# A graph layer with global attention on one core: normalised Q kept in two fp16 parts, V scaled by one power of two and rounded to fp16 parts, Q turned by fp16 products

## The chip, the core and the metric

The kernel runs on one core of one Trainium2 chip. The metric is the device time of one execution in microseconds. The core's engines work side by side, each on its own queue of instructions: TensorE (PE) for matrix products, VectorE (DVE), ScalarE (ACT), GpSimd (POOL), which here mostly issues gathers, and SyncE (SP), which issues plain DMAs.

## The reference

6250 nodes with 512 features each, and 106,250 directed edges (both directions of 50,000, and a loop for each node, src and dst sorted by dst):

```python
Q = relu(x @ Wq + bq)
V = x @ Wv + bv
# _former
Q = relu(layer_norm(Q, 1.0, 0.0))
H = sum(Q, axis=1, keepdims=True) ** 2
m = (max(H) - min(H)) * 2
H = pi / (2.0 * m) * H
cosQ, sinQ = Q * cos(H), Q * sin(H)
out = cosQ @ (cosQ.T @ V) + sinQ @ (sinQ.T @ V)
norm = cosQ @ sum(cosQ, axis=0)[:, None] + sinQ @ sum(sinQ, axis=0)[:, None] + 1e-10
former = out / norm
# _gcn: deg = edges into a node, dinv = rsqrt(deg)
gcn = segment_sum((x @ Wg)[src] * (dinv[src] * dinv[dst])[:, None], dst) + bg
out = relu(layer_norm(former + gcn + V, gamma, beta))
result = layernorm(x + out)
```

## The kernel before

The nodes are 49 tiles of 128 rows (the last has 106). A float32 matrix product is made of three products of rounded parts: hi by hi, hi by lo, lo by hi. The helper `products` issues them (L1260, L1261, L1262) for each block of 128 of the inner dimension, four blocks to a tile. The parts of x, of the weights and of the sweeps are in fp32r, a four-byte rounded type.

**Table, until about 345 us.** PE computes x @ Wg for each tile, and a histogram of the edges gives the degrees. ACT and DVE pack each row of the table `scaled_g` as a pair of fp16 halves with a power of two as its scale (L605, L845). The last 12 tiles (FUSED) have their V and Q made here as well, beside the table (`beside_g`, `keep_beside_g`). SP stores the table.

**Chunks, from about 345 us to the end.** Each tile of destination nodes has 18 chunks of 128 edges (PER_TILE), and a few tiles have one more. For each chunk POOL issues a gather of 128 table rows into one of 9 buffers (L541), DVE writes a one-hot matrix with the scales (L1022), and PE multiplies it with the fp16 hi and lo halves of the rows (L1381, L1383). A gather waits until PE has read the buffer of nine chunks earlier. A chunk is one step `q`, and beside the chunks each engine's code goes through the same steps and does the dense work that a table of step numbers puts there (`in_flight(begin, tiles, q)`). The engines meet only by semaphores, and each takes its own instructions strictly in order:

- QV, steps -18 to 206: V and Q of the other 37 tiles, six steps a tile, 24 products a tile. DVE adds the biases (`v_keep`, `q_bias`) and takes mean and variance (`q_variance`, `q_factors`); ACT rectifies, normalises Q in place in `nodes` and sums its rows (`q_rectify`, `q_root`, `q_normalise`, L632), and stores V to DRAM (`v_store`).
- Angles, steps 207 (ANGLES) to 213: DVE finds maximum and minimum of H (`spread_extremes`), PE turns them (`turn_extremes`), DVE makes the factor (`scale_angles`, L1069 to L1074), PE spreads it to all partitions (`spread_factor`, L1434), DVE reduces the angles (`reduce_angles`), ACT takes sine and cosine and rounds them into `cs`, DVE splits them (`split_angles`). PE can't start the sweeps before.
- Cosine sweep, steps 214 to 376, ten steps for three tiles: cosQ.T @ V, and the column sums of cosQ and sinQ (L1446, L1449). For each tile SP loads V, ACT rounds Q into `f_hi` (L694) and V times the cosine into `v_hi` (L696, `m_round`), DVE makes the rests `f_lo` (L1101) and `v_lo` (L1102, `m_split`), and PE does 12 products (`m_products`).
- Sine sweep, steps 383 to 529, three steps for a tile: the same with the sine, without the column sums.
- Output, from step 536, seven steps for a tile: PE turns a tile of Q by four float32 transposes (`o_turn`, L1306), ACT and DVE split it, PE does 24 products with the two moments and eight small ones for the norm (L1501, L1502), and DVE and ACT make both layer norms.

Of the kernel before, what the change touches and what calls it, by code (L numbers as in the profile page):

```python
# [19 lines left out]
BIG = 4096.0  # L20
PAIR = 520
# [8 lines left out]
def done(n):  # L30
    return n + (1 + LEAD)
# [6 lines left out]
def build_layer(nc, x, src, dst, Wq, bq, Wv, bv, Wg, bg, gamma, beta, out):  # L38
# [45 lines left out]
    with ctx:  # L84
# [15 lines left out]
        pairs = sb("pairs", [P, PAIRS, PAIR], F32)  # L100
        operands = sb("operands", [P, 8, D], F32R)
# [12 lines left out]
        ident_r = sb("ident_r", [P, P], F32R)  # L114
# [8 lines left out]
        zeros_r = sb("zeros_r", [P, P], F32R)  # L123
# [7 lines left out]
        cs = sb("cs", [P, TILES, 4], F32R)  # L131
# [11 lines left out]
        ln_eps = small[:, 15:16]  # L143

# [87 lines left out]
        for name in (  # L232
# [7 lines left out]
            "q_kept", "angle_ready", "cos_sin_ready", "m_summed", "m_hi", "moment_ready",  # L240
# [66 lines left out]

        def late(t, at):

            return at - 2 - at // 3 if t == QV_TILES - 1 and at > 4 else at  # L310

        def m_parts(g):

            slot = g % 4
            return [operands[:, 4 * slot + n, :] if slot < 2 else weights[:, slot, n, :] for n in range(4)]

        def m_values(g):
            return stage[:, g % 4, :] if g % 4 < 2 else pairs[:, g % 4 - 1, 0:D]
# [15 lines left out]
        def _(sp):  # L334
# [85 lines left out]
            def combine_load(seq):  # L420

                sp.wait_ge(s["combined_stored"], seq * 16)
                sp.dma_start(combine[:, :], dram_rows(values, seq, P)).then_inc(s["combine_loaded"], 16)
# [54 lines left out]
        def _(pool):  # L478
# [53 lines left out]
            def gather_tile(seq, surplus):  # L532
# [3 lines left out]
                for k in range(PER_TILE):  # L536
# [7 lines left out]
                    ).then_inc(landed[k % RING], 16)  # L544
                with pool.If(surplus > 0):
# [23 lines left out]
        def _(act):  # L569
            for name in ("g_x_hi", "g_kept", "stairs_ready", "q_rect", "q_root",  # L570
                         "q_kept", "m_hi", "o_hi", "o_root1", "o_root2", "o_scaled2"):
# [24 lines left out]
            def square(n):  # L596
                act.wait_ge(s["g_kept"], done(n))
                act.wait_ge(s["squared"], n)
                act.activation(squares_out, tile_of(nodes, n), ACT.Square, accum_out=column(row_square, n))\
# [18 lines left out]

            def q_rectify(t):
# [9 lines left out]
            def q_normalise(t):  # L629
                q, st = q_tile(t), stats[:, nth(t) % 3, :]  # L630
                act.wait_ge(s["q_scaled"], done(nth(t)))
                act.activation(q, q, ACT.Relu, scale=st[:, 3:4], bias=st[:, 4:5],  # L632
                               accum_out=column(row_sum, t)).then_inc(s["q_kept"], 1)

            def beside_g(u):
                if QV_TILES <= u - 1 < TILES:
                    v_store(u - 1)
                    q_rectify(u - 1)
# [7 lines left out]
            for t in range(0, TILES):  # L646
# [25 lines left out]
                for n in range(squares_until(t - 1), squares_until(t)):  # L672
                    square(n)
# [14 lines left out]
            def m_round(g):  # L688

                f_hi, _, v_hi, _ = m_parts(g)  # L690
                t, sweep = g % TILES, g // TILES

                act.wait_ge(s["m_summed"], freed(g, 4))
                act.copy(f_hi, q_tile(t))  # L694
# [891 lines left out]
```

## Time and profile before

| | us |
|---|---|
| median of 3 runs (1610.14 to 1615.76) | 1612.27 |
| the profiled execution | 1614.02 |
| its span, first to last instruction | 1612.2 |

| engine | busy us | share | instructions |
|---|---|---|---|
| PE, matmuls | 1516.8 | 94% | 7715 |
| PE, weight loads | 1025.0 | 64% | 7715 |
| DVE | 1090.6 | 68% | 3259 |
| ACT | 623.9 | 39% | 1419 |
| POOL | 921.8 | 57% | 1026 |

The chain that ended last is 72% PE and 12% DVE. The mean granted TensorE clock is 0.984 of full speed. Matmuls are pipelined and the profile models their ends, so what a matmul costs is read from start to start. POOL's share is of 1612 us, though it starts only at about 335 us, and its busy time leaves out about 0.3 us of issuing ahead of each gather.

### The profile page before, as it was taken

How to read it: one execution, taken by the hardware profiler on the slowest of the kernel's cores; microseconds unless marked ns; L12 is line 12 of the kernel's file. 1: busy time of each engine (PE TensorE's matmuls, PEld its weight loads, DVE VectorE, ACT ScalarE, POOL GpSimd, SP SyncE). 2: the span in 40 equal slices, each digit the busy share in tenths (PEclk: the TensorE clock that was granted, in tenths of full speed). 3: DMA queues.
4: the chain of work that ended last, by engine and by line, in shares of the span. 5: the costliest groups of instructions: out<-in, count | busy, mean ns of one | idle time of the engine just before them, and what ended most of it. 6: DMA issues, size and time to landing. Idle time of an engine off the chain costs nothing.

```text
span 1612.2 us, 24721 instructions
## 1 busy us (share of the span) xinstructions
PE 1516.8 (94%) x7715; PEld 1025.0 (64%) x7715; DVE 1090.6 (68%) x3259; ACT 623.9 (39%) x1419; POOL 921.8 (57%) x1026
## 2 busy tenths in 40 slices
PE   4788899999999998999998999998999999999994
PEld 3566678766666664656565666665777777677763
DVE  6899756745556556655556565556878877878784
ACT  5999876631222223222222333222333333333332
POOL 0000000047677676777776777776777777777772
PEclk9999999999999998999999999999999999999998
DMA  6344444489999998888887888888999999999894
GB/s 230 138 155 160 169 146 148 167 274 316 323 319 316 326 319 273 285 281 281 265 275 245 279 278 278 286 271 287 290 295 310 305 309 285 312 294 307 287 304 129
DMA packets 172756, 423.86 MB, mean 263 GB/s; under 512 B 24142, under 2 KB 25802, under 8 KB 172616
## 3 DMA queue, kind: packets, MB, share of 16 engines
q0 software_dynamic: 71120, 236.74, 46.9%
q1 hardware_dynamic: 79980, 146.16, 26.3%
q10 hardware_dynamic: 21516, 39.29, 6.4%
q8 instruction: 64, 1.05, 0.3%
q14 instruction: 76, 0.62, 0.1%
HBM read 351.42 MB, written 70.67 MB: 262 GB/s over the span
## 4 chain that ended last, share of the span: by engine, by line
PE 72%; DVE 12%; DMA 5%; ACT 5%; issue 3%; POOL 2%; SPq 0%; POOLq 0%; ACTq 0%; DVEq 0%
PE bank L1260 15%; PE bank L1261 15%; PE bank L1262 15%; PE bank L1381 12%; PE bank L1383 11%; DVE stage L928 3%; DMA scaled_g<-pairs 2%; DVE stage L924 2%; PE bank L1306 2%; POOL gathered L541 2%; DVE operands L937 2%; ACT pairs L605 1%; DMA gathered<-scaled_g,index_slots 1%; PE bank L1502 1%; ACT operands L590 1%
## 5 line engine op out<-in xcount | busy, mean ns | idle before, releaser
L541 POOL DMA_INDIRECT gathered<-scaled_g,index_slots x882 | 882.4, 1000 | 318.2 <-issue 187.5
L1022 DVE TENSOR_SCALAR one_hot<-iota_bf,dst_in_tile,gathered 128x128 bf16<-128x128 bf16 x882 | 268.8, 328 | 305.6 <-DMA gathered<-scaled_g,index_slots 282.6
L1260 PE MATMUL bank<-weights,operands 128*128 128x512 f32 x784 | 396.3, 505 | 7.6 <-DVE stage L944 5.8
L1381 PE MATMUL bank<-gathered,one_hot 128*128 128x512 f16 x882 | 346.8, 393 | 22.0 <-DVE one_hot L1022 21.9
L1383 PE MATMUL bank<-gathered,one_hot 128*128 128x512 f16 x882 | 339.1, 384 | 0.0
L1261 PE MATMUL bank<-weights,operands 128*128 128x512 f32 x784 | 312.0, 398 | 0.0
L1262 PE MATMUL bank<-weights,operands 128*128 128x512 f32 x784 | 311.0, 397 | 0.0
L1381 PEld LDWEIGHTS bank<-gathered,one_hot 128*128 128x128 bf16 x882 | 85.3, 97 | 209.9 <-issue 134.4
L526 POOL COPY dst_slots<-dst_cols 128x18 f32 x49 | 12.5, 255 | 334.6 <-issue 332.1
L1260 PEld LDWEIGHTS bank<-weights,operands 128*128 128x128 f32 x784 | 149.3, 190 | 71.9 <-DVE stage L944 8.1
L1262 PEld LDWEIGHTS bank<-weights,operands 128*128 128x128 f32 x784 | 148.3, 189 | 36.4
L1261 PEld LDWEIGHTS bank<-weights,operands 128*128 128x128 f32 x784 | 149.6, 191 | 22.4
L712 ACT ACTIVATE operands<-stage,stats 128x512 fp32r<-128x512 f32 x98 | 70.9, 724 | 221.6 <-DVE stats L1150 219.2
L611 ACT ACTIVATE stage<-iota_bf,combine 128x128 bf16<-128x128 bf16 x372 | 115.8, 391 | 8.2 <-DVE combine L817 6.3
L1260 PE MATMUL bank<-operands 128*128 128x512 f32 (+1 forms) x200 | 101.1, 506 | 0.0
L1383 PEld LDWEIGHTS bank<-gathered,one_hot 128*128 128x128 bf16 x882 | 88.4, 100 | 14.8 <-issue 3.9
L1260 PE MATMUL bank<-weights 128*128 128x512 f32 x192 | 97.1, 506 | 0.0
L694 ACT CAST operands<-nodes 128x512 fp32r<-128x512 f32 x50 | 30.9, 618 | 152.1 <-PE bank L1262 127.6
L632 ACT ACTIVATE nodes<-nodes,stats 128x512 f32<-128x512 f32 x49 | 39.8, 812 | 121.0 <-DVE stats L965 121.0
L694 ACT CAST weights<-nodes 128x512 fp32r<-128x512 f32 x48 | 29.7, 619 | 146.2 <-PE bank L1262 116.3
L1260 PE MATMUL bank<-gathered,operands 128*128 128x512 f32 (+1 forms) x196 | 84.7, 432 | 0.0
L928 DVE TENSOR_SCALAR stage<-iota_bf,nodes 128x128 bf16<-128x128 bf16 x465 | 83.4, 247 | 0.0
(233 smaller groups left out, 2501.6 us busy)
## 6 DMA issues: line engine op xcount, KB each, us to landing
stage<-in_x SPq DMA_DIRECT2D x96, 256.0 KB, 4.0
turned_x<-operands SPq DMA_DIRECT2D x37, 512.0 KB, 3.0
operands<-turned_x SPq DMA_DIRECT2D x37, 512.0 KB, 6.2
gathered<-scaled_g,index_slots POOLq DMA_INDIRECT x882, 5.0
stage<-values SPq DMA_DIRECT2D x50, 256.0 KB, 5.3
scaled_g<-pairs SPq DMA_DIRECT2D x49, 260.0 KB, 2.0
pairs<-scaled_g SPq DMA_DIRECT2D x49, 260.0 KB, 4.5
values<-stage ACTq DMA_DIRECT2D x49, 256.0 KB, 4.3
```

Source lines behind the costliest of these rows:

```text
L541: pool.indirect_dma_start(out=plain(row_ring[k % RING]), out_offset=None, in_=table, in_offset=bass.IndirectOffsetOnAxis(ap=index_slots[:, ...
L611: last = act.activation(mod_hot[b % 2][:, HOTS + n, :], iota_bf[:, :], ACT.Sign, bias=column(stair_edge, b * STAIRS + n))
L632: act.activation(q, q, ACT.Relu, scale=st[:, 3:4], bias=st[:, 4:5], accum_out=column(row_sum, t)).then_inc(s["q_kept"], 1)
L694: act.copy(f_hi, q_tile(t))
L712: act.activation(operands[:, 5 + n % 2, :], stage[:, 2 + j, :], ACT.Square, bias=st[:, 1:2], accum_out=st[:, 2:3]).then_inc(s[f"o_squared{ ...
L928: last = dve.tensor_scalar(mod_hot[half][:, c, :], iota_bf[:, :], column(dst_mod, c0 + c), None, ALU.is_equal)
L1022: dve.tensor_scalar(one_hot[:, k % HOT, :], iota_bf[:, :], column(dst_in_tile, seq % 2 * PER_TILE + k), scale_of(row), ALU.is_equal, ALU.m ...
L1260: pe.matmul(out_ap, a_hi, b_hi, start=start and n == 0, stop=False, skip_group_check=True)
L1261: pe.matmul(out_ap, a_hi, b_lo, start=False, stop=False, skip_group_check=True)
L1262: last = pe.matmul(out_ap, a_lo, b_hi, start=False, stop=stop and n == len(pairs) - 1, skip_group_check=True)
L1381: pe.matmul(gcn_banks[seq % 2][:, :], one_hot[:, k % HOT, :], hi, start=k == 0, stop=False, skip_group_check=True)
L1383: pe.matmul(gcn_banks[seq % 2][:, :], one_hot[:, k % HOT, :], lo, start=False, stop=False, skip_group_check=True).then_inc(s["chunk_summed ...
```

## The change

**Q.** `q_normalise` writes the normalised Q in float32 to a spare buffer (`q_room`). A second ACT instruction writes 1024 times that (UP), rounded to fp16, into the first half of the tile's row in `nodes`, and DVE writes the rest, also fp16, into the second half (`q_pair`, four steps of the table after `q_factors`). Both sweeps take these halves as they are: the copy `f_hi` and the subtraction `f_lo` are gone.

**V.** ACT squares each tile of V as it is kept and sums its rows (`v_square`). Their maximum over all nodes, turned on PE with the extremes of H, gives one power of two. It is multiplied into the cosines and sines (`cos_sin_v`), so that V times them fits fp16, and `v_hi` and `v_lo` are fp16. The moments are scaled back when they are split (`moment_down`). All products of the two sweeps are fp16 by fp16.

**Turning.** `o_turn` multiplies the fp16 halves with an fp16 identity, two matmuls for each block, in place of one float32 transpose.

**Waits.** `v_keep` waits for the square of the tile two before; PE's first sweep also waits for `q_paired`, and ACT's first rounding waits for `cs_split`. ACT's table of late steps for the last tile of QV is written out (`LAST_TILE`), with `q_normalise` at 9 in place of 8.

```diff
+UP = 1024.0
+        with nc.sbuf_tensor("operands_f16", [P, 8, 2 * D], F16) as operands_f16:
+            pass
         operands = sb("operands", [P, 8, D], F32R)
+        LAST_TILE = {4: 4, 7: 3, 9: 4, 10: 5, 12: 6, 13: 7, 15: 9, 17: 11}
         def m_parts(g):
-            slot = g % 4
-            return [operands[:, 4 * slot + n, :] if slot < 2 else weights[:, slot, n, :] for n in range(4)]
+            return operands_f16[:, g % 4, 0:D], operands_f16[:, g % 4, D:2 * D]
+            def v_square(t, squares):
+                act.wait_ge(s["squared"], squares)
+                if nth(t) > 0:
+                    act.wait_ge(s["v_squared"], done(nth(t) - 1))
+                act.activation(squares_out, stage[:, 3 + v_slot(t), :], ACT.Square,
+                               accum_out=column(row_v_square, t)).then_inc(s["v_squared"], 1)
             def q_normalise(t):
                 act.wait_ge(s["q_scaled"], done(nth(t)))
-                act.activation(q, q, ACT.Relu, scale=st[:, 3:4], bias=st[:, 4:5],
+                act.wait_ge(s["q_paired"], freed(nth(t), 2))
+                act.activation(q_room(t), q, ACT.Relu, scale=st[:, 3:4], bias=st[:, 4:5],
                                accum_out=column(row_sum, t)).then_inc(s["q_kept"], 1)
+                act.wait_ge(s["q_kept"], done(nth(t)))
+                act.activation(halves(q)[0], q_room(t), ACT.Copy, scale=UP).then_inc(s["q_hi"], 1)
             def m_round(g):
                 act.wait_ge(s["m_summed"], freed(g, 4))
-                act.copy(f_hi, q_tile(t))
                 act.wait_ge(mv_loaded[g % 4], g // 4 * 16 + 16)
-                act.activation(v_hi, m_values(g), ACT.Copy, scale=column(cos_sin, t * 2 + sweep))\
+                act.activation(v_hi, m_values(g), ACT.Copy, scale=column(cos_sin_v, g % TILES * 2 + g // TILES))\
                     .then_inc(s["m_hi"], 1)
             def moments_hi(sweep):
-                    act.copy(weights[:, 2 * sweep, b, :], stage[:, 2 + b, :]).then_inc(s["moment_hi"], 1)
+                    act.activation(weights[:, 2 * sweep, b, :], stage[:, 2 + b, :], ACT.Copy, scale=moment_down)\
+                        .then_inc(s["moment_hi"], 1)
+                    act.wait_ge(s["cs_split"], 1)
                     m_round(0)
             def v_keep(t):
+                dve.wait_ge(s["v_squared"], freed(nth(t), 2))
+            def q_pair(t):
+                hi, lo = halves(q_tile(t))
+                dve.wait_ge(s["q_hi"], done(nth(t)))
+                dve.scalar_tensor_tensor(lo, q_room(t), UP, hi, ALU.mult, ALU.subtract).then_inc(s["q_paired"], 1)
             def scale_angles():
+                link(dve.tensor_reduce(small[0:1, 8:9], banks[3][0:1, 2 * P:3 * P], AX.X, ALU.max))
+                link(dve.tensor_scalar(small[0:1, 8:9].bitcast(I32), small[0:1, 8:9].bitcast(I32), 24, 23,
+                                       ALU.arith_shift_right, ALU.arith_shift_left))
+                link(dve.tensor_scalar(small[0:1, 8:9], small[0:1, 8:9], 2.0 ** 50, 2.0 ** -60, ALU.mult, ALU.max))
+                link(dve.reciprocal(small[0:1, 7:8], small[0:1, 8:9]))
             def split_angles():
+                dve.tensor_scalar(cos_sin_v[:, :], cos_sin[:, :], v_factor, None, ALU.mult)
             def m_split(g):
-                dve.tensor_tensor(f_lo, q_tile(t), plain(f_hi), ALU.subtract)
-                dve.scalar_tensor_tensor(v_lo, m_values(g), column(cos_sin, t * 2 + sweep),
-                                         plain(v_hi), ALU.mult, ALU.subtract).then_inc(s["m_split"], 1)
+                dve.scalar_tensor_tensor(v_lo, m_values(g), column(cos_sin_v, g % TILES * 2 + g // TILES), v_hi,
+                                         ALU.mult, ALU.subtract).then_inc(s["m_split"], 1)
             def turn_extremes():
+                pe.matmul(banks[3][0:1, 2 * P:3 * P], small[:, 2:3], ident[:, :], start=True, stop=True)\
             def m_products(g, blocks):
-                f_hi, f_lo, v_hi, v_lo = m_parts(g)
+                f_hi, f_lo = halves(q_tile(t))
+                v_hi, v_lo = m_parts(g)
             def o_turn(n, slot):
-                turn(turned_banks[slot], q_tile(n), P).then_inc(s["o_turned"], 1)
+                for b in range(B):
+                    block, cols = turned_banks[slot][:, b * P:(b + 1) * P], slice(b * P, (b + 1) * P)
+                    hi, lo = halves(q_tile(n))
+                    pe.matmul(block, hi[:, cols], ident_h[:, :], start=True, stop=False)
+                    last = pe.matmul(block, lo[:, cols], ident_h[:, :], start=False, stop=True)
+                last.then_inc(s["o_turned"], 1)
```

On DVE in the cosine sweep, the chunks' one-hots (L1022) stand with a pair of instructions for each tile, `f_lo` (L1101) and `v_lo` (L1102):

```order
L1022 TENSOR_SCALAR one_hot<-iota_bf,dst_in_tile,gathered 128x128
L1101 TENSOR_TENSOR weights<-nodes,weights 128x512
L1102 SCALAR_TENSOR_TENSOR weights<-pairs,cos_sin,weights 128x512
L1022 TENSOR_SCALAR one_hot<-iota_bf,dst_in_tile,gathered 128x128 x3
L1101 TENSOR_TENSOR weights<-nodes,weights 128x512
L1102 SCALAR_TENSOR_TENSOR weights<-pairs,cos_sin,weights 128x512
L1022 TENSOR_SCALAR one_hot<-iota_bf,dst_in_tile,gathered 128x128
```

In the changed kernel (one-hots L1061, `combine_tile` L1091) each tile has one, `v_lo` (L1150):

```order
L1061 TENSOR_SCALAR one_hot<-iota_bf,dst_in_tile,gathered 128x128 x2
L1150 SCALAR_TENSOR_TENSOR operands_f<-operands,cos_sin_v,operands_f 128x512
L1061 TENSOR_SCALAR one_hot<-iota_bf,dst_in_tile,gathered 128x128 x3
L1091 SCALAR_TENSOR_TENSOR combine<-bank,dinv,combine 128x512
L1150 SCALAR_TENSOR_TENSOR operands_f<-operands,cos_sin_v,operands_f 128x512
L1061 TENSOR_SCALAR one_hot<-iota_bf,dst_in_tile,gathered 128x128 x3
L1150 SCALAR_TENSOR_TENSOR operands_f<-operands,cos_sin_v,operands_f 128x512
L1061 TENSOR_SCALAR one_hot<-iota_bf,dst_in_tile,gathered 128x128 x4
L1150 SCALAR_TENSOR_TENSOR operands_f<-operands,cos_sin_v,operands_f 128x512
```

One 512-column instruction of the two is gone from each of the 98 visits, and the one-hots move up behind it.

On DVE in the angles, `scale_angles` (L1069 to L1074) is followed by a one-hot and by `reduce_angles` (from L1078):

```order
L1069 TENSOR_REDUCE small<-bank 1x1
L1070 TENSOR_REDUCE small<-bank 1x1
L1071 TENSOR_TENSOR small<-small 1x1
L1072 TENSOR_SCALAR small<-small 1x1
L1073 RECIPROCAL small<-small 1x1
L1074 TENSOR_SCALAR small<-small 1x1
L1022 TENSOR_SCALAR one_hot<-iota_bf,dst_in_tile,gathered 128x128
L1078 COPY small<-bank 128x1
L1079 TENSOR_SCALAR stage<-stage,small 128x49
L1081 TENSOR_SCALAR stage<-stage 128x49
```

In the changed kernel `scale_angles` is L1110 to L1120, and two `q_pair` (L1003) come behind the one-hot, ahead of `reduce_angles`:

```order
L1110 TENSOR_REDUCE small<-bank 1x1
L1111 TENSOR_REDUCE small<-bank 1x1
L1112 TENSOR_TENSOR small<-small 1x1
L1113 TENSOR_SCALAR small<-small 1x1
L1114 RECIPROCAL small<-small 1x1
L1115 TENSOR_REDUCE small<-bank 1x1
L1116 TENSOR_SCALAR small<-small 1x1
L1118 TENSOR_SCALAR small<-small 1x1
L1119 RECIPROCAL small<-small 1x1
L1120 TENSOR_SCALAR small<-small 1x1
L1061 TENSOR_SCALAR one_hot<-iota_bf,dst_in_tile,gathered 128x128
L1003 SCALAR_TENSOR_TENSOR nodes<-stage,nodes 128x512 x2
```

Four small linked instructions and two of 512 columns now stand between the turned extremes and the reduction of the angles.

On PE in the output stage, a tile of Q is turned by four transposes (L1306) between the chunks' products and the first product of the tile before:

```order
L1381 MATMUL bank<-gathered,one_hot 128x512
L1383 MATMUL bank<-gathered,one_hot 128x512
L1306 MATMUL bank<-ident,nodes 128x128 x4
L1260 MATMUL bank<-weights,operands 128x512
L1261 MATMUL bank<-weights,operands 128x512
L1262 MATMUL bank<-weights,operands 128x512
L1501 MATMUL bank<-sums,operands 128x4
```

In the changed kernel eight fp16 matmuls stand there (L1547 with the hi half, L1548 with the lo half):

```order
L1431 MATMUL bank<-gathered,one_hot 128x512
L1433 MATMUL bank<-gathered,one_hot 128x512
L1547 MATMUL bank<-ident_h,nodes 128x128
L1548 MATMUL bank<-ident_h,nodes 128x128
L1547 MATMUL bank<-ident_h,nodes 128x128
L1548 MATMUL bank<-ident_h,nodes 128x128
L1547 MATMUL bank<-ident_h,nodes 128x128
L1548 MATMUL bank<-ident_h,nodes 128x128
L1547 MATMUL bank<-ident_h,nodes 128x128
L1548 MATMUL bank<-ident_h,nodes 128x128
L1310 MATMUL bank<-weights,operands 128x512
L1311 MATMUL bank<-weights,operands 128x512
```

Nothing around them moved.

## Rows read from the trace of the kernel before

**Rows 1.** Stretches by busy us of each engine, clock, DMA share.

```profile
core 0: us, PE busy (x) PEld busy (x) DVE busy (x) ACT busy (x) POOL busy (x), PEclk, DMA share, GB/s
230.00:320.00 90.00, 89.18 (x401) 70.45 (x399) 57.59 (x170) 59.82 (x127) 0.00 (x0) 1.00 0.43 156
360.00:626.00 266.00, 266.00 (x1167) 170.03 (x1166) 149.46 (x422) 56.31 (x127) 189.93 (x218) 1.00 0.94 316
645.00:875.00 230.00, 230.00 (x1016) 138.46 (x1013) 130.56 (x301) 59.53 (x96) 169.57 (x183) 1.00 0.86 274
890.00:1094.00 204.00, 203.50 (x893) 128.35 (x892) 116.65 (x270) 55.80 (x90) 159.62 (x167) 1.00 0.87 279
1130.00:1600.00 470.00, 460.26 (x2349) 325.35 (x2347) 375.84 (x1198) 163.93 (x374) 337.54 (x372) 1.00 0.90 293
```

**Rows 2.** Timeline of PE in the cosine sweep: start us, us, instruction.

```profile
800.52 0.39 PE L1381 MATMUL bank<-gathered,one_hot 128*128 128x512 f16 x1
...
801.39 0.17 PE L1398 MATMUL bank<-zero_bf 128*128 128x8 bf16 x1
...
803.27 0.39 PE L1381 MATMUL bank<-gathered,one_hot 128*128 128x512 f16 x1
803.50 0.38 PE L1383 MATMUL bank<-gathered,one_hot 128*128 128x512 f16 x1
803.52 0.58 PE L1260 MATMUL bank<-operands 128*128 128x512 f32 x1
...
804.41 0.39 PE L1381 MATMUL bank<-gathered,one_hot 128*128 128x512 f16 x1
```

**Rows 3.** Costliest groups in the sine sweep, 890 to 1094 us: xcount | busy, mean ns | idle.

```profile
L541 POOL DMA_INDIRECT gathered<-scaled_g,index_slots x147 | 153.7, 1045 | 43.5 <-issue 30.8 <-PE bank L1383 11.7 <-DVE one_hot L1022 0.9
...
L1102 DVE SCALAR_TENSOR_TENSOR operands<-stage,cos_sin,operands 128x512 fp32r<-128x512 f32 x24 | 17.8, 743 | 0.0
...
L1101 DVE TENSOR_TENSOR operands<-nodes,operands 128x512 fp32r<-128x512 f32 x24 | 16.5, 687 | 3.4 <-ACT operands L696 3.4
```

**Rows 4.** The same view of the QV stage, 360 to 626 us.

```profile
L541 POOL DMA_INDIRECT gathered<-scaled_g,index_slots x192 | 184.5, 961 | 71.3 <-issue 44.4 <-PE bank L1383 26.8
```

**Rows 5.** The same view of the cosine sweep, 645 to 875 us.

```profile
L541 POOL DMA_INDIRECT gathered<-scaled_g,index_slots x161 | 164.3, 1020 | 58.9 <-issue 33.4 <-PE bank L1383 25.3
```

**Rows 6.** Timeline of all engines in the sine sweep.

```profile
1053.02 0.68 DVE L1101 TENSOR_TENSOR weights<-nodes,weights 128x512 fp32r<-128x512 f32 x1
...
1053.22 1.31 POOL L541 DMA_INDIRECT gathered<-scaled_g,index_slots  x1 [0.30 <-issue]
...
1058.28 0.95 POOL L541 DMA_INDIRECT gathered<-scaled_g,index_slots  x1 [0.30 <-issue]
```

**Rows 7.** Chain of work that ended last, across the angles: start us, us, what.

```profile
631.56 1.71 ACT nodes L632 x4
...
635.24 0.29 DVE small L1069
...
636.61 0.39 PE bank L1434 x2
...
640.15 0.32 DVE one_hot L1022
```

**Rows 8.** Costliest groups while the table is built, 200 to 330 us.

```profile
L845 DVE SCALAR_TENSOR_TENSOR pairs<-nodes,row_factor,pairs 128x512 f16<-128x512 f32 x49 | 35.8, 742 | 6.4 <-ACT pairs L605 6.4
L605 ACT ACTIVATE pairs<-nodes,row_factor 128x512 f16<-128x512 f32 x49 | 34.5, 718 | 39.0 <-DMA scaled_g<-pairs 38.3 <-DVE row_factor L838 0.5
```

**Rows 9.** Timeline of PE in the output stage.

```profile
1203.12 0.60 PE L1306 MATMUL bank<-ident,nodes 128*128 128x128 f32 x4
...
1203.80 0.41 PE L1261 MATMUL bank<-weights,operands 128*128 128x512 f32 x1
```

**Rows 10.** Timeline of PE in the histogram part.

```profile
42.70 0.39 PE L1321 MATMUL bank<-stage 128*128 128x49 bf16 x9 [0.93 <-ACT stage L611]
42.93 0.48 PE L1260 MATMUL bank<-gathered,operands 128*128 128x512 f32 x1
```

More of the change, by code:

```diff
@@ L122, in build_layer @@
         dst_in_tile = sb("dst_in_tile", [P, 2 * PER_TILE], F32)
[L123 removed]
+        ident_h = sb("ident_h", [P, P], F16)
+        row_v_square = sb("row_v_square", [P, TILES], F32)
+        cos_sin_v = sb("cos_sin_v", [P, 2 * TILES], F32)
         dinv = sb("dinv", [P, TILES], F32)
@@ L143, in build_layer @@
         ln_eps = small[:, 15:16]
+        v_factor, moment_up, moment_down = small[:, 11:12], small[:, 13:14], small[:, 14:15]
         part = lambda n, w=COLS: nodes[:, n * COLS:n * COLS + w]
@@ L742, in _ @@
                     act.wait_ge(s["cos_sin_ready"], 1)
-                    act.copy(cs[:, :, 0:2], cos_sin[:, :].rearrange("p (t c) -> p t c", c=2)).then_inc(s["cs_rounded"], 1)
+                    act.activation(cs[:, :, 0:2], cos_sin[:, :].rearrange("p (t c) -> p t c", c=2), ACT.Copy, scale=UP)\
+                        .then_inc(s["cs_rounded"], 1)
+                    act.wait_ge(s["cs_split"], 1)
                     m_round(0)
@@ L977, in beside_g @@
                     q_factors(u - 3)
+                if QV_TILES <= u - 4 < TILES:
+                    q_pair(u - 4)
             g_split(0, 0, P)
@@ L999, in _ @@
             keep_beside_g(TILES)
-            for u in (TILES, TILES + 1, TILES + 2):
+            for u in (TILES, TILES + 1, TILES + 2, TILES + 3):
                 beside_g(u)
@@ L1210, in _ @@
                         q_factors(t)
+                    if at == late(t, 17):
+                        q_pair(t)
                 if q == ANGLES:
@@ L1428, in turn_extremes @@
                 pe.matmul(banks[3][0:1, 0:P], small[:, 0:1], ident[:, :], start=True, stop=True)
-                pe.matmul(banks[3][0:1, P:2 * P], small[:, 1:2], ident[:, :], start=True, stop=True)\
+                pe.matmul(banks[3][0:1, P:2 * P], small[:, 1:2], ident[:, :], start=True, stop=True)
+                pe.matmul(banks[3][0:1, 2 * P:3 * P], small[:, 2:3], ident[:, :], start=True, stop=True)\
                     .then_inc(s["extremes_turned"], 1)
@@ L1433, in spread_factor @@
                 pe.wait_ge(s["spread_step"], 2)
-                pe.matmul(banks[2][:, 0:1], ones[:, :], small[0:1, 6:7], start=True, stop=True)\
+                pe.matmul(banks[2][:, 0:3], ones[:, :], small[0:1, 6:9], start=True, stop=True)\
                     .then_inc(s["factor_spread"], 1)
@@ L1440, in m_products @@
                 r = rows_of(t)
-                f_hi, f_lo, v_hi, v_lo = m_parts(g)
+                f_hi, f_lo = halves(q_tile(t))
+                v_hi, v_lo = m_parts(g)
                 f, v = (f_hi[0:r], f_lo[0:r]), (v_hi[0:r], v_lo[0:r])
@@ L1463, in m_begin @@
                 if sweep == 0:
-                    pe.matmul(banks[7][:, :], zeros_r[:, :], operands[:, 2, :], start=True, stop=False,
+                    pe.matmul(banks[7][:, :], zero_bf[:, :], m_parts(0)[0], start=True, stop=False,
                               skip_group_check=True)
                 for b in range(B):
-                    pe.matmul(banks[3 + b][:, :], zeros_r[:, :], operands[:, 4 * sweep + 2, :],
+                    pe.matmul(banks[3 + b][:, :], zero_bf[:, :], m_parts(sweep * TILES)[0],
                               start=True, stop=False, skip_group_check=True)
```

59 lines of the change are left out of this document (37 added, 22 removed).

## The prediction

> **What bounds the kernel now.** I read the stretches first [rows 1]. In QV and in both sweeps PE is busy for all of the time (266.00 of 266, 230.00 of 230, 203.50 of 204 us) at the full clock, while DVE has about 57%. So in these stages what PE issues sets the time, unless something else is level with it. POOL is: in the sine sweep its 147 gathers are busy 153.7 us and stand behind 43.5 us of idle time [rows 3], which is 0.296 us each, the same 0.30 us of issuing that stands ahead of each gather in the timeline [rows 6]. Together they are 197.2 us, and the rest of the 204 is what lays out the next tile, eight times, and one gather for an extra chunk. POOL has no slack there: PE and POOL are level. In QV 192 gathers take 184.5 + 71.3 = 255.8 of 266 us [rows 4], of which 192 x 0.30 = 57.6 is issuing and the other 13.7 is waiting for PE or layout: some 10 us of slack. In the cosine sweep 164.3 + 58.9 = 223.2 of 230 [rows 5], with 58.9 - 161 x 0.30 = 10.6 us of waiting. In the output stage PE is busy 460.26 of 470 [rows 1]. Between the stages the angles are a chain of small work: from 631.56 to 640.15 it runs through ACT, DVE and PE in turn [rows 7].
>
> **Sweeps, PE's side.** One step of the sweep, two fp16 matmuls and three fp32r products, takes 804.41 - 803.27 = 1.14 us from start to start [rows 2]. Four fp16 matmuls in a row take 801.39 - 800.52 = 0.87 us, 0.2175 each [rows 2]. Five of them would be 1.088, so a block saves 0.052 us. There are 49 x 4 = 196 blocks in a sweep: 10.3 us each. The cosine sweep also has 98 matmuls for the sums; at the same price they save about 98 x 0.012 = 1.2. PE's demand falls by **11.5 us in the cosine sweep and 10.3 in the sine sweep**.
>
> **Sweeps, POOL's side.** A gather alone takes 0.95 us; one that starts 0.2 us into a DVE instruction with two inputs from SBUF takes 1.31 [rows 6]. In the sine sweep the mean is 1045 ns [rows 3]: 147 x 0.095 = 14 us more than alone, over 46 L1101, 46 L1102 and 16 instructions that add a tile's own rows (eight tiles, two each), 108 in all: 0.13 us each. QV, with only the latter kind (11 tiles, 22), has 961 ns [rows 4], 192 x 0.011 = 2.1 us, 0.10 each, which fits. L1101 goes: 46 x 0.13 = 6 us. The Trainium skill states that POOL shares a read and a write interface with DVE and conflicts with DVE instructions that have two SBUF inputs or run in a two-port mode (Advanced Engine Details and Errata, GPSIMD Details); the stretched gather of rows 6 agrees, and by that rule `q_pair` in QV conflicts as well. `v_lo` stays; that it writes and reads fp16 doesn't shorten it, since L845, of the same form with an fp16 result and second input, takes 742 ns and L1102 743 [rows 3, 8]. POOL then needs 204 - 6 = 198 us for the sine sweep, PE 204 - 10.3 = 193.7. POOL is late next. The nine buffers are ahead by a few us when the sweep begins, and PE may use that up. I count 1.5 us, between 0 and the 4.3 that would bring it to PE's own limit. **Sine sweep: -7.5 us** (from 0, if POOL isn't relieved and the buffers give nothing, to -10.3). In the cosine sweep POOL's 10.6 us of waiting and 49 x 0.13 = 6.4 of relief cover PE's gain: **-11.5** (to -8 if the slack isn't even).
>
> **Turning.** Four float32 transposes and the product behind them take 1203.80 - 1203.12 = 0.68 us [rows 9]; less 0.23 for the product (a third of the 1.14 - 2 x 0.22 that three take [rows 2]), 0.45. Eight fp16 matmuls of 128 columns come instead. From below, nine bf16 matmuls of 49 columns, each with a new 128x128 stationary matrix, take 0.23 us, 26 ns each [rows 10], so the weight load doesn't hold them back. A quarter of 0.2175 is 0.054, eight are 0.44. From above, each could cost what a transpose does, 0.11: 0.90. I take 0.44, by the columns, as the stationary load is the same in rows 10: **0 us**, with -11 (at 26 ns each, 49 x 0.22) and +22 (49 x 0.45) as the ends. By the Trainium skill (TensorE: Matmul & The Clock Gate, Wait — 56ns, not 53.3ns?) a warm matmul takes its columns at 2.4 GHz and 2.5 ns, eight 0.445 us; where the sequencer's microcode decodes matmuls it takes about 62 ns for each, eight 0.50, which as an estimate would add 2 to 3 us over 49 tiles. The 26 ns of rows 10 speaks against the second.
>
> **Angles.** On the chain as it stands [rows 7] come: on ACT the fp16 copy of the tile before, ahead of the last sums, some 0.72 us [rows 8] and two waits (+0.9); the reduction of the squares on DVE and the third matmul on PE (+0.35); four small linked instructions in `scale_angles`, at 1.37 us for six (636.61 - 635.24 [rows 7]) 0.23 each (+0.9); two `q_pair` of 0.74 [rows 8], of which the wait for PE hides 0.4 (+1.1); two small ones in `reduce_angles` (+0.4); `cos_sin_v` (+0.25). The first `v_hi` starts only behind `cs_split`, but the split behind it is one instruction in place of two, and PE is still at its last chunks then: -0.4 to +1. Sum 3.9, less 0.4: **+3.5 us** (2.5 to 6). These hold up chunks too: one-hots stand on DVE behind `reduce_angles`, and PE waits for them.
>
> **QV.** ACT gets 37 squares and 37 copies, about 1.5 us in each tile's 8.3; it is busy 56.31 of 266 [rows 1]: hidden. DVE gets a `q_pair` of 0.74 a tile and goes from 56% to 65%. It waits for `q_hi`, and the next one-hots are queued behind it; but ACT has four steps, about 5.5 us, for 1.8 us of work. On POOL 37 x 0.13 = 4.8 us come to 10 us of slack. **+0.5 us** (0 to 5, if the slack isn't there where it is needed).
>
> **Fused tiles and table.** PE is busy 89.18 of 90 us, DVE 57.59, ACT 59.82 [rows 1], at about ten tiles. ACT gets 1.5 us a tile (66% to 83%), DVE 0.74 (64% to 72%), and PE waits there already for V's bias on DVE. Beyond it the last `q_pair` hold DVE for some 4 us before QV's first `v_keep`, with three tiles of products between. **+1.5 us** (0 to 5).
>
> **Moments.** Eight ACT instructions with a scale in place of casts, 0.72 against about 0.65, and eight on DVE of 0.74 against 0.68: **+0.5 us**.
>
> **Sum.** -11.5 - 7.5 + 0 + 3.5 + 0.5 + 1.5 + 0.5 = -13.0 us. The profiled execution took 1614.0 us (span 1612.2), 1.8 above the median of 1612.3. So 1601.0 for it, and **1599.3 us** for the median.
>
> **The rivals.**
> - *PE is the bound throughout.* POOL's lead covers the sine sweep, and the extra work of QV and table hides: -11.5 - 10.3 + 3.5 + 0.5 = -17.8, 1594.5 us. For it: the gathers are mostly 0.95, and fewer stretched ones may fall well. Against: POOL's 198 is above PE's 194. 19%.
> - *POOL is not relieved.* A gather that escapes L1101 meets the next instruction, v_lo's part stays and grows. The sine sweep gains the 1.5 us of the buffers alone: -7.0, 1605.3 us. For it: POOL is full in rows 3. Against: stretched gathers follow the count of two-input instructions between rows 3 and 4. 11%.
> - *The work is only moved.* The splits leave the sweeps, but QV and the fused tiles pay +5 each in place of 2.0: -13.0 + 8.0 = -5.0, 1607.3 us, no measurable change. For it: the PE waits on DVE among the fused tiles. Against: the slack of rows 1 and 4. 8%.
> - *The turn becomes the price (slower).* In the output stage each small fp16 matmul pays what a transpose does, 0.11 us, since each brings its own stationary matrix: +22 us, 1621 us. It decides from 0.45 + 13.0/49 = 0.72 us for the eight on, 0.09 each. For it: rows 9 is the only matmul of 128 columns. Against: rows 10. 7%.
>
> **How the numbers follow.** The forecast has 55%, the rivals 19, 11, 8 and 7. 0.3%, about what a measurement of this kernel can tell from no change, is 4.8 us: faster is below 1607.4, slower above 1617.1. The first three cases are faster, 85%, less 1% at their edges: 0.84. The moved work straddles the bound and counts as same, with that 1%: 0.09. The turn is slower: 0.07. The range goes down to 1588 (PE-bound, with a turn of 50 ns a matmul and the clock's dips shorter) and up to 1609, which takes in all but the turn and the edges.
>
> **What would show it.** In the profile after: five fp16 matmuls of a sweep's step in 1.09 us from start to start; PE with short waits for one-hots in the sine sweep (some 3 of about 196 us) and none in the cosine sweep; a mean gather of about 1.00 us in the sine sweep and 0.98 to 0.97 in QV; eight matmuls of a turn in 0.44 us; 3.5 us more between QV's last product and the first of the sweep. A turn of 0.7 us, a mean gather still at 1.04 or above, or PE waits among the fused tiles of more than 5 us would make the prediction wrong.

## The result, and the profile after

| | before | after |
|---|---|---|
| median of 6 runs, us | 1612.31 (1610.14 to 1615.76) | 1630.28 (1629.19 to 1632.06) |
| profiled execution, us (its span) | 1614.02 (1612.2) | 1628.85 (1627.0) |
| mean granted clock | 0.984 | 0.980 |

After over before is 1.0112, with a 95% interval of 1.0099 to 1.0125. The change costs 18.0 us where 13.0 were to be gained. The profiled executions lie 14.8 us apart, since the one of before was above its median and the one of after below; where the text compares places in the two traces, it is these 14.8 that are shared out.

First the stretches of after. Three of the five of [rows 1] stand here, shifted by the delay at the start of each (none, then 13 and 23 us). The columns are the same: stretch, its length, busy time and count of PE, PE's weight loads, DVE, ACT and POOL, granted clock (1.00 is 2.4 GHz), DMA share, GB/s.

```profile
230.00:320.00 90.00, 81.62 (x353) 63.85 (x352) 52.70 (x149) 61.23 (x133) 0.00 (x0) 0.96 0.36 130
...
658.00:888.00 230.00, 230.00 (x983) 86.58 (x982) 101.01 (x248) 35.75 (x50) 162.15 (x179) 0.99 0.85 268
913.00:1117.00 204.00, 197.09 (x915) 88.64 (x914) 100.67 (x242) 35.33 (x50) 155.96 (x173) 0.99 0.90 291
```

Two things differ in kind. Among the fused tiles (230 to 320) PE is busy 81.6 of 90 us, where it was 89.2, at a clock of 0.96. And the cosine sweep (658 to 888) is full on PE, as before, and yet came out longer. The busy column can't say why.

The delay at fixed points of the work says where the time went. A chunk is one gather with its two matmuls; the table gives the start of the second of them on PE, with the chunks counted from 0 at QV's first. The delays and parts are taken before rounding.

| place | before, us | after, us | delay | this part |
|---|---|---|---|---|
| chunk 0 (fused tiles and table done) | 346.4 | 359.5 | 13.1 | +13.1 |
| chunk 198 (late in QV) | 620.6 | 633.8 | 13.2 | +0.1 |
| chunk 213 (behind the angles) | 643.5 | 660.4 | 16.9 | +3.8 |
| chunk 376 (end of the cosine sweep) | 877.1 | 900.1 | 23.0 | +6.1 |
| chunk 383 (start of the sine sweep) | 892.1 | 915.5 | 23.4 | +0.4 |
| chunk 529 (end of the sine sweep) | 1094.3 | 1107.1 | 12.8 | -10.6 |
| chunk 881 (the last) | 1595.7 | 1610.3 | 14.5 | +1.7 |

The sine sweep gained what the change was to give; the cosine sweep, with the same products, lost. The one difference is the sums: 98 matmuls of `nodes` with `cs` (L1498 with 4 stationary columns, L1501 with 2). PE's timeline, start, duration and instruction:

```profile
822.33 0.17 PE L1448 MATMUL bank<-zero_bf 128*128 128x8 bf16 x1
822.42 0.38 PE L1498 MATMUL bank<-nodes,cs 128*4 128x512 f16 x1
822.73 0.39 PE L1310 MATMUL bank<-operands_f,nodes 128*128 128x512 f16 x1
822.96 0.38 PE L1311 MATMUL bank<-operands_f,nodes 128*128 128x512 f16 x1
823.17 0.38 PE L1312 MATMUL bank<-operands_f,nodes 128*128 128x512 f16 x1
823.49 0.38 PE L1501 MATMUL bank<-nodes,cs 128*2 128x512 f16 x1
823.79 0.39 PE L1310 MATMUL bank<-operands_f,nodes 128*128 128x512 f16 x1
...
824.45 0.38 PE L1431 MATMUL bank<-gathered,one_hot 128*128 128x512 f16 x1
...
825.53 0.38 PE L1431 MATMUL bank<-gathered,one_hot 128*128 128x512 f16 x1
```

Read the distances of the starts, not the durations, which overlap. The step without sums, five matmuls, takes 825.53 - 824.45 = 1.08 us, 0.216 a matmul. But 823.49 - 823.17 = 0.32 lead into a sums matmul and 823.79 - 823.49 = 0.30 out of it. Over the whole sweep the usual (median) excess over 0.216 is 0.093 on the way in, 0.094 on the way out and 0.010 at the matmul after that: 0.197 us for each, 98 x 0.197 = 19.3 us. Busy time hides it, since a matmul's 0.38 covers the gap. The weight loads show it from the other side:

```profile
822.11 0.10 PEld L1448 LDWEIGHTS bank<-zero_bf 128*128 128x128 bf16 x1
822.42 0.08 PEld L1498 LDWEIGHTS bank<-nodes,cs 128*4 128x4 f16 x1 [0.21 <-issue]
822.73 0.10 PEld L1310 LDWEIGHTS bank<-operands_f,nodes 128*128 128x128 f16 x1 [0.23 <-issue]
822.75 0.10 PEld L1311 LDWEIGHTS bank<-operands_f,nodes 128*128 128x128 f16 x1
```

The load for L1311 starts at 822.75, ahead of its matmul at 822.96. The narrow one starts at 822.42, with its own matmul, and so does the 128-column one behind it (822.73). In the trace of before the sums and the products were fp32r, and a sums matmul stood 0.23 us ahead of the next, like the products among themselves:

```profile
801.42 0.40 PE L1446 MATMUL bank<-operands,cs 128*4 128x512 f32 x1
801.65 0.39 PE L1260 MATMUL bank<-operands 128*128 128x512 f32 x1
```

The fused tiles come next. Longest waits, all engines, 230 to 320 us, of before (engine, line, released by; total us, times, longest):

```profile
ACT pairs L605 <- DMA scaled_g<-pairs: 30.2, 11, 4.2
DVE operands L937 <- ACT operands L590: 25.7, 8, 4.7
PE bank L1260 <- DVE stage L944: 0.8, 2, 0.4
```

and of after:

```profile
DVE operands L967 <- ACT operands L607: 32.9, 8, 5.0
ACT pairs L624 <- DMA scaled_g<-pairs: 29.7, 9, 4.6
PE bank L1310 <- DVE stage L975: 8.3, 5, 2.4
```

ACT waits for a DMA, DVE for ACT and, now, PE for DVE. ACT's timeline of after shows one period:

```profile
270.24 2.24 ACT L624 ACTIVATE pairs<-nodes,row_factor 128x512 f16<-128x512 f32 x3 [2.73 <-DMA scaled_g<-pairs]
...
272.39 0.61 ACT L642 ACTIVATE squares_out<-stage 128x512 bf16<-128x512 f32 x1
...
274.64 0.63 ACT L662 ACTIVATE nodes<-combine 128x512 f16<-128x512 f32 x1
275.18 0.57 ACT L607 CAST operands<-bank 128x512 fp32r<-128x512 f32 x1
...
281.00 2.19 ACT L624 ACTIVATE pairs<-nodes,row_factor 128x512 f16<-128x512 f32 x3 [4.01 <-DMA scaled_g<-pairs]
...
285.88 0.57 ACT L607 CAST operands<-bank 128x512 fp32r<-128x512 f32 x1
```

and DVE's, in the same stretch:

```profile
275.78 0.69 DVE L967 TENSOR_TENSOR operands<-bank,operands 128x512 fp32r<-128x512 f32 x1 [5.03 <-ACT operands L607]
...
277.44 0.68 DVE L1003 SCALAR_TENSOR_TENSOR nodes<-combine,nodes 128x512 f16<-128x512 f32 x1
278.04 0.75 DVE L875 SCALAR_TENSOR_TENSOR pairs<-nodes,row_factor,pairs 128x512 f16<-128x512 f32 x1
...
280.94 0.68 DVE L975 TENSOR_TENSOR stage<-bank,bias 128x512 f32<-128x512 f32 x1
...
286.47 0.69 DVE L967 TENSOR_TENSOR operands<-bank,operands 128x512 fp32r<-128x512 f32 x1 [4.26 <-ACT operands L607]
```

It is a ring. ACT packs rows of the table (L624) once the store before has left `pairs`; behind the packing it does its V and Q work, the new square (L642) and copy (L662) included, and only then casts `operands` (L607). DVE waits 5.03 us for that cast, and only after it, and after its own new `q_pair` (L1003), makes the rest of the packed rows (L875); their store releases ACT again. From one cast to the next are 285.88 - 275.18 = 10.70 us; before, the same cast (L590) came at 262.94 and 271.74, 8.80 apart. From start to start the square takes 0.6 us, the copy 0.5 and `q_pair` 0.6, which is most of the 1.9 between the two periods. Over the last seven periods of the stage the casts go from 234.32 to 299.42 before, 9.30 us each, and from 234.06 to 308.42 after, 10.62: 9.3 us of the 13.1. The clock doesn't set this period: the one before the 10.70 us shown is as long at a granted clock of 1.00, and the one shown has 0.84, as the clock falls to its lower level (1.2 GHz) at 282.0 for 3.4 us, just after PE waited 2.4 us for DVE. The rest comes behind the last cast, where the last tiles' table rows are packed by the same three: 47.0 us to chunk 0 before, 51.1 after.

### The profile page after: what moved, and what is told of

It is laid out like the page before. It is cut to its first block, busy times and chain, and to the rows that moved or that the text cites. A ratio compares the mean times of both kernels' runs of the same rounds, so it can differ in the third digit from the quotient of the medians.

```text
span 1627.0 us, 25325 instructions
## 1 busy us (share of the span) xinstructions
PE 1518.8 (93%) x7913; PEld 936.0 (58%) x7913; DVE 1064.8 (65%) x3217; ACT 635.8 (39%) x1468; POOL 911.9 (56%) x1026
## 4 chain that ended last, share of the span: by engine, by line
PE 69%; DVE 4%; DMA 4%; ACT 3%; issue 2%; POOL 2%; SPq 0%; POOLq 0%; ACTq 0%; DVEq 0%
PE bank L1310 15%; PE bank L1311 14%; PE bank L1312 14%; PE bank L1431 11%; PE bank L1433 11%; DMA gathered<-scaled_g,index_slots 2%; POOL gathered L556 1%; DMA scaled_g<-pairs 1%; PE bank L1560 1%; PE bank L1498 1%; PE bank L1501 1%; DMA combine<-values 1%; ACT pairs L624 1%; PE bank L1547 1%; PE bank L1548 1%
## 5 line engine op out<-in xcount | busy, mean ns | idle before, releaser
L1061 DVE TENSOR_SCALAR one_hot<-iota_bf,dst_in_tile,gathered 128x128 bf16<-128x128 bf16 x882 | 271.2, 327 | 346.5 <-DMA gathered<-scaled_g,index_slots 310.8
L1310 PE MATMUL bank<-weights,operands 128*128 128x512 f32 x784 | 397.9, 508 | 17.0 <-DVE stage L975 12.2
L1311 PE MATMUL bank<-weights,operands 128*128 128x512 f32 x784 | 312.5, 399 | 0.0
L723 ACT ACTIVATE operands_f<-operands,cos_sin_v 128x512 f16<-128x512 f32 x98 | 70.0, 721 | 349.8 <-PE bank L1312 269.0
L1311 PEld LDWEIGHTS bank<-weights,operands 128*128 128x128 f32 x784 | 150.2, 192 | 22.4
L1310 PE MATMUL bank<-operands_f,nodes 128*128 128x512 f16 x392 | 149.6, 382 | 0.0
L1312 PE MATMUL bank<-operands_f,nodes 128*128 128x512 f16 x392 | 148.5, 379 | 0.0
L1311 PE MATMUL bank<-operands_f,nodes 128*128 128x512 f16 x392 | 148.5, 379 | 0.0
L749 ACT ACTIVATE stage<-stage,stats 128x512 f32<-128x512 f32 (+1 forms) x49 | 39.9, 815 | 102.7 <-DVE stats L1233 102.7
```

The source lines that it names most:

```text
L723: act.activation(v_hi, m_values(g), ACT.Copy, scale=column(cos_sin_v, g % TILES * 2 + g // TILES))\
L749: act.activation(z, z, ACT.Identity, scale=stats[0:r, j, 3:4], bias=stats[0:r, j, 4:5])\
L1061: dve.tensor_scalar(one_hot[:, k % HOT, :], iota_bf[:, :], column(dst_in_tile, seq % 2 * PER_TILE + k), scale_of(row), ALU.is_equal, ALU.m ...
L1310: pe.matmul(out_ap, a_hi, b_hi, start=start and n == 0, stop=False, skip_group_check=True)
L1311: pe.matmul(out_ap, a_hi, b_lo, start=False, stop=False, skip_group_check=True)
L1312: last = pe.matmul(out_ap, a_lo, b_hi, start=False, stop=stop and n == len(pairs) - 1, skip_group_check=True)
```

## The experiments

Two theories stood against each other. By the one (A in the expectations), the narrow weight loads cost the cosine sweep its 19 us, and the ring (C) costs the fused tiles theirs. By their rivals, the sums cost something for being fp16 at all or for having few columns in general, and the fused tiles are late for the engines' total work, which no order cures. Each ratio is against the kernel before, timed beside it (1612.23 us in the first group, 1612.73 in the second, 1613.92 in the third). The differences in us are of medians, which across these groups can be off by the 1.7 us that lie between the three.

**The sums with 128 stationary columns.** The same matmuls read a window of 128 columns that begins with the four of the tile; the other results land in rows of the bank that nobody reads.

```diff
-                        pe.matmul(banks[7][0:4, :], cs[0:r, t, :], f[0], start=False, stop=False,
+                        pe.matmul(banks[7][0:CS_COLS, :], cs_room[0:r, 4 * t:4 * t + CS_COLS], f[0], start=False, stop=False,
```

(and so for `f[1]`; CS_COLS is 128, and `cs` is a view of `cs_room`, whose end is set to 0)

> The changed kernel, with the two matmuls for the column sums taking 128 columns of cs as their stationary matrix (the tile's own four and what stands behind them) in place of four and two; only the first four rows of their result are read, so the result gains one product of the two rests and is otherwise the same. Theory A (a narrow fp16 weight load breaks the row of 128-column ones: 0.093 us before it, 0.094 behind it and 0.010 at the next, 0.197 for each of 98): all matmuls of the cosine sweep are 0.216 us apart, the sweep is 19 us shorter, 1611 us. Rival B (the sums cost this for another reason, their bank or their moving operand): still 0.309 about them, 1630 us.

Measured: 1611.03 us, ratio 0.9997 (0.9984 to 1.0011), 19.2 us below after. PE's timeline:

```profile
823.21 0.38 PE L1436 MATMUL bank<-gathered,one_hot 128*128 128x512 f16 x1
823.43 0.38 PE L1501 MATMUL bank<-nodes,cs_room 128*128 128x512 f16 x1
823.64 0.38 PE L1313 MATMUL bank<-operands_f,nodes 128*128 128x512 f16 x1
823.86 0.38 PE L1314 MATMUL bank<-operands_f,nodes 128*128 128x512 f16 x1
...
824.29 0.38 PE L1504 MATMUL bank<-nodes,cs_room 128*128 128x512 f16 x1
```

0.22 us everywhere. A load of 32 times as many weights is the one that costs nothing extra.

**The same with 64 columns.** CS_COLS is 64.

> The same with 64 columns as the stationary matrix. If only the full 128 columns load like the others (theory A in its strict form), the gaps stay 0.309 and the time 1630 us. If the cost goes with how narrow the load is, about half of it goes, 1620 us. Rival B: 1630 us with no difference to the run with 128.

Measured: 1632.55 us, ratio 1.0128 (1.0106 to 1.0150): nothing gained.

```profile
824.66 0.40 PE L1501 MATMUL bank<-nodes,cs_room 128*64 128x512 f16 x1
825.00 0.39 PE L1313 MATMUL bank<-operands_f,nodes 128*128 128x512 f16 x1
825.22 0.38 PE L1314 MATMUL bank<-operands_f,nodes 128*128 128x512 f16 x1
```

0.34 us out of it, where it was 0.31 with 4 columns; into it 0.31, as before. So the cost isn't narrowness by degrees: at 64 columns it is no smaller than at 4, and at 128 it is gone. By the Trainium skill (TensorE: Matmul & The Clock Gate, Weight-path perf modes — Fast Weight Load (FWL) and DoubleRow) the fast weight load is on where there are 128 weights and the type is not FP32. The two runs agree with that condition as to when the cost appears: where fp16 loads that meet it and fp16 loads that don't stand side by side.

But crossing that condition is not enough for the cost. In before each step of the sweep crosses it twice, between the chunks' bf16 loads and the products' fp32r loads of 128 columns (0.10 and 0.19 us in PE's loads):

```profile
801.42 0.19 PEld L1260 LDWEIGHTS bank<-operands 128*128 128x128 f32 x1
...
803.27 0.10 PEld L1381 LDWEIGHTS bank<-gathered,one_hot 128*128 128x128 bf16 x1 [0.28 <-issue]
```

The chunk's load starts only with its matmul there too (803.27 in [rows 2]), and yet the step takes 1.14 us, of which 2 x 0.216 and 3 x 0.232 for the matmuls among their own kind make 1.13: about 0.01 us for both changes. What the runs show is a cost among loads of two-byte types; that the mode of loading causes it is argued, not shown.

**128 columns in the kernel before**, where the sums are fp32r. The edit is the same; the unused `ident_r` made room.

> The kernel before with 128 columns of cs, in fp32r, as the stationary matrix of the sums. Theory A: in fp32r a narrow load costs nothing (0.230 us from start to start), so nothing changes, 1612 us. If narrow loads cost as such, it would be faster; if the wide ones cost more loading, slower by up to 98 x 0.1 = 10 us.

Measured: 1612.73 us, ratio 0.9996 (0.9985 to 1.0007). Among fp32r products a narrow load costs nothing, so nothing is gained by widening it.

**Both sums matmuls side by side** (after, narrow as it is):

```diff
-                    if sweep == 0 and b == 1:
+                    if sweep == 0 and b == 0:
```

> The changed kernel, with the two matmuls for the sums one right behind the other, ahead of the tile's first product. If the cost is paid where a narrow fp16 load and a 128-column one meet (in and out), half of it goes: 49 x 0.19 = 9.5 us, 1621 us, with one gap of 0.309 into the pair, 0.216 inside it and 0.309 out. If each narrow load pays by itself, 0.309 also inside the pair, about 0.1 a tile less or nothing: 1625 to 1630 us.

Measured: 1620.30 us, ratio 1.0044 (1.0028 to 1.0060), 10.0 us below after.

```profile
825.60 0.38 PE L1433 MATMUL bank<-gathered,one_hot 128*128 128x512 f16 x1
825.91 0.38 PE L1498 MATMUL bank<-nodes,cs 128*4 128x512 f16 x1
826.12 0.38 PE L1501 MATMUL bank<-nodes,cs 128*2 128x512 f16 x1
826.44 0.39 PE L1310 MATMUL bank<-operands_f,nodes 128*128 128x512 f16 x1
```

0.31 in, 0.21 between the two, 0.32 out. Among these two-byte loads the price is for changing between narrow and 128 columns, not for the narrow load itself; half the changes, half the price.

**ACT's order in the fused tiles** (after):

```diff
+                beside_g(t)
                 for n in range(pairs_until(t - 1), pairs_until(t)):
                     pair_hi(n)
-                beside_g(t)
```

`beside_g` is the V and Q work, the new square and copy among it. It now stands ahead of the packing, in time in which ACT had waited for the DMA.

> The changed kernel, with ACT's work on V and Q of the fused tiles put ahead of the packing of table rows instead of behind it. Theory C (a ring of waits sets the fused tiles: ACT packs, DVE packs, SP stores, and ACT waits for the store before it packs again; the new square and copy stand in that ring): PE's waits for V's bias among the fused tiles fall from 10 us to under 3, the first chunk comes 8 to 12 us earlier, 1620 us. Rival D (DVE alone is late, from q_pair and its wait): no change, 1630 us.

Measured: 1613.49 us, ratio 1.0011 (0.9998 to 1.0024), 16.8 us below after, more than expected. Chunk 0 moves from 359.5 to 341.6 us, 5 ahead of before's 346.4; the last seven periods take 62.5 us (74.4 in after, 65.1 before), and behind the last cast come 46.4. PE's waits for V's bias up to the first chunk fall from 12.2 to 5.9 us, not under 3 as expected. The stretch from 230 to 320 us, and the waits in it:

```profile
230.00:320.00 90.00, 89.79 (x404) 71.76 (x403) 62.27 (x179) 71.62 (x155) 0.00 (x0) 1.00 0.46 164
```

```profile
DVE operands L967 <- ACT operands L607: 18.6, 8, 3.8
ACT pairs L624 <- DMA scaled_g<-pairs: 11.8, 10, 1.9
```

ACT does more work in the 90 us than after did (71.6 against 61.2), and PE is full again, at a clock of 1.00. DVE's `q_pair` is still there, so by itself it is not what made the tiles late (rival D).

**The same order in the kernel before:**

> The kernel before with the reordering alone. Theory C: the ring was level with PE's work before, so little is to be had, 3 to 5 us (PE waits 5.8 us for V's bias, 3.0 of them at the end of the stage): 1608 us. If the reordering were good by itself, apart from the change's new work: -10 or more, 1602 us.

Measured: 1608.38 us, ratio 0.9976 (0.9964 to 0.9988), 4.3 us faster; chunk 0 comes at 340.7 us, 5.7 earlier. So the ring stood in the kernel before too, and of the 16.8 us some 4 were never the change's. The remaining 12.5 are about the 13.1 that the change lost there.

**One more ACT instruction in the ring of before**, a second Relu of Q in each fused tile, about 0.6 us:

```diff
+                if t >= QV_TILES:
+                    act.activation(q, q, ACT.Relu).then_inc(s["rect_first"], 1)
+                    act.wait_ge(s["rect_first"], nth(t) + 1)
                 act.activation(q, q, ACT.Relu).then_inc(s["q_rect"], 1)
```

> The kernel before, with one ACT instruction more in each fused tile (Q is rectified twice), 0.63 us and a wait. Theory C: the ring was already as long as PE's work for a tile, so most of it shows, about +5 us over the tiles that pack rows, 1617 us. Rival D: ACT has the time, 1612 us.

Measured: 1616.53 us, ratio 1.0024 (1.0013 to 1.0034): 4.3 us slower (2.1 to 5.5) for one instruction a tile on an engine that was busy two thirds of the time. In the trace the usual period of the ring is 9.5 us in place of 8.8, and the last seven take 68.3 in place of 65.1; chunk 0 comes 1.9 us later, so the rest of the 4.3 isn't placed.

```profile
PEld bank L1263 <- DVE stage L947: 6.2, 5, 1.7
PE bank L1263 <- DVE stage L947: 3.9, 4, 1.2
```

PE's waits for V's bias, the same as in after, appear.

**A short square** (after). `v_square` works on 8 columns of the fused tiles' V, so 504 of the 512 are left out of their sums; the wait and the instruction stay.

```diff
+                w = 8 if t >= QV_TILES else D
...
-                act.activation(squares_out, stage[:, 3 + v_slot(t), :], ACT.Square,
+                act.activation(squares_out[:, 0:w], stage[:, 3 + v_slot(t), 0:w], ACT.Square,
```

> The changed kernel, with the square of V of the fused tiles over 8 columns in place of 512, which leaves the other columns out of the sum; it takes about 0.4 us less in each of 12 tiles. Theory C: what stands in ACT's part of the ring shows nearly in full, 12 x 0.4 = 5 us less, 1625.5 us. Rival D: 1630 us.

Measured: 1627.17 us, ratio 1.0079 (1.0056 to 1.0103), 3.1 us below after. By the two ratios it is 0.0033, 5 us, and their intervals leave about 1 to 10, so the time alone says little. The ring says more: its usual period is 10.3 us in place of 10.7, which is the 0.4 taken away, and chunk 0 comes 3.3 us earlier. The square's length is a part of the loss, not the most of it.

**Both cures** (128 columns, and the order):

> The changed kernel with both cures: 128 columns of cs as the stationary matrix of the sums, and V and Q of the fused tiles ahead of the packing on ACT. If the two losses are apart, the gains add: 1630.3 - 19.2 - 16.8 = 1594 us. If POOL sets the cosine sweep once PE is faster there, less: up to 1598 us.

Measured: 1591.96 us, ratio 0.9865 (0.9845 to 0.9886). This beats both kernels: 20.8 us below the kernel before, 38.3 below after, against 19.2 + 16.8 = 36.0 for the two alone. Against before, the cosine sweep is 12.8 us shorter and the sine sweep about 8.4.

**The last two `q_pair` behind the angles** (on top of both), to shorten the way to the first zero matmul of the sweep:

```diff
-                    if at == late(t, 17):
+                    if at == late(t, 17) and q != ANGLES + 2:
                         q_pair(t)
...
                     reduce_angles()
+                    q_pair(QV_TILES - 2)
+                    q_pair(QV_TILES - 1)
```

> The run with both cures, and the last two q_pair of QV behind the reduction of the angles on DVE instead of ahead of it. They stand on the chain through the angles for 1.35 us, so QV's last product and the sweep's first are 1.0 to 1.4 us closer and the time is about 1591 us. If they only fill a wait, no change.

Measured: 1592.42 us, ratio 0.9868 (0.9851 to 0.9886), no difference from both, though 1.0 to 1.4 us would lie within the intervals. From QV's last product to that zero matmul pass 21.9 us, in place of 22.2 with both (17.5 before, 21.6 after): 0.3 us for the 1.35 that the two instructions take, so most of it only filled a wait.

## Why the prediction was wrong

It said 1599.3 us, 1588 to 1609; it was 1630.3. By its terms:

- **Fused tiles and table, +1.5 (0 to 5): measured +13.1. The step failed.** It took ACT's 66% to 83% and DVE's 64% to 72% as room. The idle time was the ring's waiting for itself, and one side of it stood in [rows 8] to be seen: 38.3 us in which the packing (L605) waited for the store. An instruction added between the packing and the cast lengthens the ring by its whole length. The period grew from 9.3 to 10.6 us on average, and the usual one from 8.8 to 10.7. One Relu more in the old kernel (8.8 to 9.5) and the short square in the new one (10.7 to 10.3) show this an instruction at a time, and the new order takes the loss away with all the added work still there. The lower clock (0.96 in the stretch, 1.00 with the new order) goes with PE's waits; by an estimate it is worth at most 90 x 0.04 = 3.6 us of PE's work, and it doesn't set the ring's period, which is the same at a clock of 1.00. The prediction's own sign against itself, PE waits of more than 5 us among the fused tiles, appeared: 8.3.
- **Sweeps, PE's side, -11.5 in the cosine sweep: measured +6.1. The step failed** in one of its two parts. "At the same price they save about 98 x 0.012" gave the sums matmuls the price of their neighbours, 0.2175. No row of before had a narrow fp16 load among wide ones, so by the prediction's own manner this was an unseen operation to be bounded from both sides, and it was given one value. The other part held: five matmuls take 1.08 us (1.09 said), and with 128 columns the sweep gains 13.0 against before (12.8 with both cures).
- **Sweeps, POOL's side: sine sweep -7.5 (0 to -10.3): measured -10.6.** The relief came as worked out. Costliest groups on POOL in the sine sweep: 990 ns a gather, from 1045, where 1.00 us was said (968 in QV, 0.97 to 0.98 said).

```profile
L556 POOL DMA_INDIRECT gathered<-scaled_g,index_slots x153 | 151.4, 990 | 47.5 <-issue 30.4 <-PE bank L1433 16.1 <-DVE one_hot L1061 0.9
```

  It has now 16.1 us of waiting for PE behind it. So in this trace POOL was not late next, as the term had it; the first rival, PE as the bound throughout, fits it better. PE's waits for one-hots there are 6.9 us, 5.0 of it at the very end. But the gain is not a fixed one: with nothing changed in this sweep, it is 8.5 us with 128 columns, 8.4 with both cures and 7.5 with the sums side by side, so the 7.5 of the forecast lies at the edge of what the traces show. What makes them differ was not looked for.
- **Turning, 0: held.** Eight matmuls are 0.056 us apart, 0.445 in all, where 0.44 was said, so the slow rival's trigger (0.09) is far:

```profile
1217.01 0.22 PE L1547 MATMUL bank<-ident_h,nodes 128*128 128x128 f16 x1
1217.07 0.22 PE L1548 MATMUL bank<-ident_h,nodes 128*128 128x128 f16 x1
...
1217.40 0.22 PE L1548 MATMUL bank<-ident_h,nodes 128*128 128x128 f16 x1
```

- **Angles, +3.5: measured +3.8. QV, +0.5: +0.1. Moments, +0.5 for both: +0.4 for the first.** They held in size, though with the two `q_pair` moved only 0.3 us of the 1.1 given to them came back.
- **Output stage:** +1.7 us that no term had. The same stage differs from before's by 0.7 to 2.1 us in the traces of the other variants of the changed kernel, and by -2.4 to +1.1 in those of the old one, so not much of it need be real.

The two missed terms are (13.1 - 1.5) + (6.1 + 11.5) = 29.2 us, and the miss of the median is 31.0. The slow rival looked for the price of fp16 in the stationary loads of the output stage, and it was in those of the cosine sweep. With both defects cured the kernel takes 1592.0, 7.3 below the forecast. In its trace the table stage accounts for most of that: it ends 4.8 us earlier than before's, where +1.5 was forecast. Both sweeps give about 1 us more than forecast (12.8 and 8.4), and QV and the angles cost about as much more (+1.2 and +4.4).

## What to carry to other kernels

Where two engines and a store wait for each other in turn, their busy shares say nothing about room: follow one tile round the ring, take its period from the starts of one instruction, and put any added work where an engine waits, not between a release and what it releases. Before a product's type is changed, list every shape of stationary operand among it; one that isn't like its neighbours is an operation that the old trace doesn't show. And read PE by the distance of the starts, as a sweep that was 100% busy held 19 us of gaps.

## What was not expected of the hardware

- An fp16 weight load of 4 or 2 columns among two-byte ones of 128 costs about 0.09 us on the way in and as much on the way out, 0.197 in all; one of 64 costs 0.09 and 0.12. 128 columns cost nothing, and two narrow ones together pay once. A narrow fp32r load among fp32r ones costs nothing, and neither, to 0.01 us, does the change between bf16 and fp32r loads of 128 columns. The profile shows the narrow load starting together with its matmul, and so the one behind it, while the others start ahead. The Trainium skill has PE pull weight loads ahead of matmuls in flight (TensorE: Matmul & The Clock Gate, Step-by-step: what each phase is for); here that holds for 128-column neighbours (822.75 for the matmul at 822.96). What keeps it from happening at a change, the array or the queue, these runs don't tell, nor why the same late start is nearly free behind fp32r.
- One ACT instruction of about 0.6 us in each of twelve tiles made a kernel 4.3 us slower (2.1 to 5.5) whose PE was 99% busy in that stretch.
